# Pair products laid sample by row with VectorE's 32x32 transposes, in a recommendation model on one core

## What was changed

The regroup on TensorE and the copies around it go. Once both unit banks of a tile hold their products, VectorE turns them with 32x32 transposes straight from PSUM into rows, which now hold one sample a partition. Each transpose writes 32 columns of which m are wanted; the next in the same group writes over the rest, so 13 steps follow one another, each waiting for the one before (the first is two instructions, the others take two values of m at once). The stack is now done by tile with 3 transposes (6 a part, in place of 8), one ScalarE copy and one VectorE subtraction. The units of a tile are free for the next pairs only when all of its transposes are done. The places of the second tile's steps are later: its flips stand before strip 15, 16 or 17 in place of 14 (16 in the first part), its stack at strip 21, 22 or after the last one. The rows of the index, of the first layer's weights and some early scratch are laid out to match.

```diff
-NEXT_AT = [(6, 8, 9, 10, 11, 12, 14, 14, 15, 16, 17, 18, 19, 19, 20, 21) for _ in PARTS]
-
-NEXT_AT[0] = (9, 10, 12, 13, 14, 15, 16, 16, 17, 18, 18, 19, 20, 20, 21, 22)
+def next_at(number):
+
+    first = (6, 8, 9, 10, 11, 12, 13) if number else (9, 10, 12, 13, 14, 15, 16)
+    at = (16, 15, 15, 16, 16, 17, 17)[number]
+    return first + (at, at, at + 1, at + 2, at + 3, at + 4, at + 6)
...
-    steps = [[s] for s in features(following, 0) + features(following, 1) + regroups(following)] + stacks(following)
+    steps = [one for k in range(2) for one in [[s] for s in features(following, k)] + [stacks(following, k)]]
...
+        products = unit[:, :, 0:UNIT * CATS].rearrange("p u (v m) -> p m u v", m=CATS)
...
-                if kind == "pair" and step[3:] == (0, 1):
+                if kind == "pair" and step[3:] == (1, 1):
+                    tile = now["unit"] // 2
                     dve.wait_ge(unit_done, now["unit"] + 1)
-                    nc.vector.tensor_copy(unit_target(step[2], 0), products[0]).then_inc(even_unit_read, 1)
+                    if tile:
+                        dve.wait_ge(stack_done, tile)
+                    else:
+                        dve.wait_ge(rows_set, 1)
+                    for n, (few, many) in enumerate(zip(SHORT, LONG)):
+                        if n:
+
+                            dve.wait_ge(rows_step, (len(SHORT) - 1) * tile + n)
+                        if n == 0:
+                            for m in (few, many):
+                                final_turn = nc.vector.transpose(rows[:, PLACE[m]:PLACE[m] + J], products[:, m - 1])
+                        else:
+                            step_out = PLACE[many] - PLACE[few]
+                            to = bass.AP(rows[:].tensor, PLACE[few], [[COLUMNS, P], [step_out, 2], [1, J]])
+                            final_turn = nc.vector.transpose(to, products[:, few - 1:many:many - few])
+                        if n < len(SHORT) - 1:
+                            final_turn.then_inc(rows_step, 1)
+                    final_turn.then_inc(rows_made, 1)
...
-                if kind == "pair" and step[3:] == (1, 1):
-                    act.wait_ge(unit_done, now["unit"] + 1)
-                    nc.scalar.activation(unit_target(step[2], 1), products[1], ACT.Copy).then_inc(odd_unit_read, 1)
...
-                            pe.wait_ge((even_unit_read, odd_unit_read)[u], now["unit"] // 2)
-                        if now["stack"] and step[2] == 0:
-
-                            pe.wait_ge(low_y, stack_split(step[1], u))
+                            pe.wait_ge(rows_made, now["unit"] // 2)
+                            if u == 0:
+
+                                pe.wait_ge(low_y, stack_split(now["stack"] - 1))
...
                 if kind == "stack":
-                    if step[2] == 0:
-                        pe.wait_ge(rows_set, 2)
-                        pe.wait_ge(even_bank_read, upto(now["bank"], odd=False))
-                        pe.wait_ge(odd_bank_read, upto(now["bank"], odd=True))
-                    groups = CHUNK // S
-                    cols = (slice(0, HEAD), slice(HEAD, COLUMNS))[step[2]]
-                    height = cols.stop - cols.start
-                    for s in range(S):
-
-                        mm = nc.tensor.transpose(stacks_in[step[2]][0:height, :, s * groups:(s + 1) * groups],
-                                                 rows[:, s, cols], eye[:])
+                    pe.wait_ge(rows_made, now["stack"] + 1)
+                    for k, cols in enumerate(X_COLUMNS):
+                        mm = nc.tensor.transpose(stack_in[0:X_HEIGHTS[k], k, :], rows[:, cols], eye[:])
                     mm.then_inc(stack_done, 1)
```

More of the change, by code:

```diff
@@ L28, with row_of_x @@
 SLOTS = 2
[L31 to L43, removed]
+SHORT, LONG = [2] + list(range(3, 15)), [1] + list(range(15, FEATS))
+ONE = 0
+SHORT_AT, LONG_AT = 1, P
+PLACE = {m: at + sum(group[:n]) for group, at in ((SHORT, SHORT_AT), (LONG, LONG_AT)) for n, m in enumerate(group)}
+SHORT_END, LONG_END = SHORT_AT + sum(SHORT), LONG_AT + sum(LONG)
+COLUMNS = LONG_END + J
+X_COLUMNS = [slice(LONG_AT, LONG_AT + P), slice(LONG_AT + P, LONG_END), slice(ONE, SHORT_END)]
+X_HEIGHTS = [c.stop - c.start for c in X_COLUMNS] + [E]
+def row_of_x(block, row):
     if block == 3:
         return PAIRS + row
-    if block == 2 and row == TAIL:
+    if row >= X_HEIGHTS[block]:
+        return PAIRS + E
+    at = X_COLUMNS[block].start + row
+    if at == ONE:
         return PAIRS + E + 1
[L49 to L58, removed]
+    j = next(m for m in SHORT + LONG if PLACE[m] <= at < PLACE[m] + m)
+    i = at - PLACE[j]
+    return sum(FEATS - 1 - r for r in range(i)) + j - i - 1
+X_ROWS = [row_of_x(block, row) for block in range(4) for row in range(P)]
 FLIPS = [list(range(c, min(c + 4, CATS))) for c in range(0, CATS, 4)]
-REGROUPS = [list(range(q, min(q + 4, TWOS))) for q in range(0, TWOS, 4)]
 FULL = lambda n: [(k, P) for k in range(n)]
@@ L112, in features, with stacks @@
     return [("flip", part, k, 0), ("flip", part, k, 1)] + [("pair", part, k, u, h) for u in range(2) for h in range(2)]
[L115 to L120, removed]
+def stacks(part, k):
+    return [("dense", part)] * (k == 0) + [("stack", part, k)]
 def woven(strips, *inserted):
@@ L144, in first_part @@
     steps += layers[3][0:1] + layers[2][2:3] + layers[3][1:2] + early[4] + layers[3][2:3]
-    steps += features(part, 0) + piece("t3") + features(part, 1) + regroups(part) + sum(stacks(part), [])
+    steps += features(part, 0) + stacks(part, 0) + piece("t3") + features(part, 1) + stacks(part, 1)
     return steps
-NEXT_AT = [(6, 8, 9, 10, 11, 12, 14, 14, 15, 16, 17, 18, 19, 19, 20, 21) for _ in PARTS]
-NEXT_AT[0] = (9, 10, 12, 13, 14, 15, 16, 16, 17, 18, 18, 19, 20, 20, 21, 22)
+def next_at(number):
+    first = (6, 8, 9, 10, 11, 12, 13) if number else (9, 10, 12, 13, 14, 15, 16)
+    at = (16, 15, 15, 16, 16, 17, 17)[number]
+    return first + (at, at, at + 1, at + 2, at + 3, at + 4, at + 6)
+NEXT_AT = [next_at(number) for number in range(len(PARTS) - 1)]
 def out_of(part):
@@ L175 @@
 STEPS += woven(strips_of(PARTS[-1], "t1", "t2", "t3", "t4"), *out_of(PARTS[-1])) + [("out", PARTS[-1])]
-HALVES = {"flip": (range(0, 4), range(4, len(FLIPS))), "regroup": (range(0, 2), range(2, len(REGROUPS)))}
+HALVES = {"flip": (range(0, 4), range(4, len(FLIPS)))}
 KINDS = ("spread", "stack", "acc", "split", "piece", "bank", "unit", "tile", "dense", "out")
@@ L243, in made_at @@
         elif s[0] == "stack":
-            made = ("x", k if s[2] == (k == 2) else None)
+            made = ("x", k if s[2] == 1 else None)
         elif s[0] == "strip":
@@ L253, in upto, with stack_split @@
     return (number + (not odd)) // 2
-def stack_split(part, b):
-    return SO_FAR[STEPS.index(("stack", PARTS[part[0] // CHUNK - 1], b)) + 1]["split"]
+def stack_split(number):
+    return SO_FAR[[n for n, c in enumerate(COUNTS) if c["stack"]][number] + 1]["split"]
 def spread_split(part, m):
@@ L281, in dlrm @@
         feats = sb("feats", [P, GROUPS, S, FEATS])
-        prods = sb("prods", [P, CATS, CHUNK // S])
-        rows = sb("rows", [P, S, COLUMNS])
+        rows = sb("rows", [P, COLUMNS])
         h1 = sb("h1", [P, 2, 8, CHUNK], F32R)
@@ L332, in dlrm @@
         even_bank_read = sem("even_bank_read")
-        even_unit_read = sem("even_unit_read")
+        rows_step = sem("rows_step")
+        rows_made = sem("rows_made")
         tile_flipped = sem("tile_flipped")
@@ L344, in dlrm @@
         odd_bank_read = sem("odd_bank_read")
-        odd_unit_read = sem("odd_unit_read")
         spread_done = sem("spread_done")
@@ L358, in dlrm @@
         wide_x_raw, wide_w_raw = feats_flat[:, 0:B], feats_flat[:, B:B + 512]
-        stacks_in = [unit[:, b].rearrange("p (h w) -> p h w", h=2) for b in range(2)]
+        stack_in = unit[:, 0, 0:3 * P].rearrange("p (k w) -> p k w", k=3)
         out_sums, out_rows = bank[:, 3, 0:CHUNK // P], bank[0:B // P, 2, 0:P]
[L362 to L367, removed]
+        products = unit[:, :, 0:UNIT * CATS].rearrange("p u (v m) -> p m u v", m=CATS)
+        early = gathered[:, 1].rearrange("p c e -> p (c e)")
+        cat, first_row = [early.bitcast(I32)[:, k * TILES * CATS:(k + 1) * TILES * CATS].rearrange("p (t c) -> p t c", c=CATS)
                           for k in range(2)]
+        kept_rows = early[:, 2 * TILES * CATS:3 * TILES * CATS].rearrange("p (t c) -> p t c", c=CATS)
         wide_x, wide_w = wt2[:, 2].rearrange("p a n -> p (a n)"), wt2[:, 1, 1, 0:512]
@@ L417, in dense_made, with bank_copy, tile_columns @@
             return SO_FAR[n + 1]["acc"]
[L419 to L436, removed]
-            if step[2] == 0:
[L438 to L443, removed]
+        def bank_copy(n, slot):
+            c, m = FLIPS[n][0], len(FLIPS[n])
+            return (feats[:, :, :, c:c + m].rearrange("p g s c -> p c s g"),
+                    bank[:, slot, 0:m * P].rearrange("p (c s g) -> p c s g", c=m, s=S))
```

(50 more changed lines are left out.)

## The program it belongs to

```python
fm = emb_table[jnp.arange(26)[None, :], cat_idx]          # (2048, 26, 128), a gather
h = relu(dense_x @ Wd1 + bd1)                             # 13 -> 512
h = relu(h @ Wd2 + bd2)                                   # -> 256
dense = relu(h @ Wdf + bdf)                               # -> 128
Z = jnp.concatenate([fm, dense[:, None, :]], axis=1)      # (2048, 27, 128)
S = jnp.einsum('bie,bje->bij', Z, Z)
iu, ju = np.triu_indices(27, k=1)
x = jnp.concatenate([S[:, iu, ju], dense], axis=-1)       # 351 + 128
x = relu(x @ Wt1 + bt1)                                   # -> 1024
x = relu(x @ Wt2 + bt2)                                   # -> 1024
x = relu(x @ Wt3 + bt3)                                   # -> 512
x = relu(x @ Wt4 + bt4)                                   # -> 256
return sigmoid(x @ Wo + bo)
```

## Baseline

| | |
|---|---|
| time, median of 3 | 616.38 us |
| span of the profiled execution | 615.0 us |
| TensorE matmul busy | 564.8 us (92%) |
| GpSimd busy | 396.9 us (65%) |
| ScalarE busy | 239.6 us (39%) |
| VectorE busy | 214.7 us (35%) |
| chain that ended last | PE 44%, POOL 40%, issue 13% |

### Profiler output for the unedited kernel

One profiled execution on the slowest core, in us unless ns is written; L12 is line 12 of the kernel. 1 busy time (PEld: TensorE's weight loads), 2 busy tenths in 40 slices (PEclk: granted clock), 3 DMA queues, 4 the chain that ended last, 5 costly groups with the idle time before them and its releaser, 6 DMA issues.

```text
span 615.0 us, 18176 instructions
## 1 busy us (share of the span) xinstructions
PE 564.8 (92%) x8145; PEld 538.5 (88%) x8145; DVE 214.7 (35%) x493; ACT 239.6 (39%) x507; POOL 396.9 (65%) x421
## 2 busy tenths in 40 slices
PE   0997269989999899999999999999999999999997
PEld 0675269978899899999999999999999999999997
DVE  6764535632341333232333134133413232213111
ACT  1773524543432343243434243244424342424232
POOL 5777777777777777777777777777777777200000
PEclk9999669999999999999999999999999999999999
DMA  6655647995349343754367434933394437400420
GB/s 128 159 115 120 166 80 228 339 341 125 53 71 309 58 54 55 249 134 56 52 161 223 54 54 75 307 55 53 54 283 98 56 53 205 146 3 1 173 102 2
DMA packets 35604, 77.66 MB, mean 126 GB/s; under 512 B 8140, under 2 KB 24028, under 8 KB 30740
## 3 DMA queue, kind: packets, MB, share of 16 engines
q0 software_dynamic: 13312, 27.29, 27.3%
q1 hardware_dynamic: 21496, 49.01, 23.1%
q10 hardware_dynamic: 720, 0.21, 0.2%
HBM read 68.08 MB, written 8.40 MB: 124 GB/s over the span
## 4 chain that ended last, share of the span: by engine, by line
PE 44%; POOL 40%; issue 13%; DMA 1%; ACT 1%; DVE 1%; DVEq 0%
POOL gathered L510 40%; PE acc L743 36%; PE unit L799 3%; PE bank L782 3%; DMA gathered<-table,row_of 1%; PE bank L757 1%; PE unit L813 1%; ACT feats L679 1%; ACT h L650 0%; DVE feats L518 0%; ACT acc L651 0%; DVE feats L517 0%; ACT h L647 0%; DVE h L572 0%; DVE prods L525 0%
## 5 line engine op out<-in xcount | busy, mean ns | idle before, releaser
L510 POOL DMA_INDIRECT gathered<-table,row_of x416 | 396.2, 952 | 129.7 <-issue 126.5
L743 PE MATMUL acc<-h,wt 128*128 128x256 f32 (+1 forms) x2232 | 299.0, 290 | 2.1 <-DVE h L572 1.7
L743 PEld LDWEIGHTS acc<-h,wt 128*128 128x128 f32 x2232 | 277.9, 191 | 8.5 <-DVE h L572 2.5
L650 ACT ACTIVATE h<-acc,bias 128x256 fp32r<-128x256 f32 (+1 forms) x104 | 51.0, 490 | 236.9 <-PE acc L743 236.9
L572 DVE TENSOR_TENSOR h<-acc,h 128x256 fp32r<-128x256 f32 (+1 forms) x104 | 46.2, 445 | 272.5 <-ACT acc L651 257.9
L743 PE MATMUL acc<-x,wt 126*128 126x256 f32 (+2 forms) x768 | 99.0, 287 | 1.4 <-DVE x L557 1.3
L743 PEld LDWEIGHTS acc<-x,wt 126*128 126x128 f32 (+2 forms) x768 | 95.0, 194 | 2.2 <-DVE x L557 1.7
L782 PE MATMUL bank<-eye,gathered 128*128 128x128 f32 x416 | 53.4, 278 | 15.5 <-ACT feats L679 12.4
L782 PEld LDWEIGHTS bank<-eye,gathered 128*128 128x128 f32 x416 | 46.4, 142 | 19.3 <-issue 15.2
L799 PEld LDWEIGHTS unit<-feats 128*27 128x27 f32 x4096 | 43.8, 106 | 19.5 <-issue 8.2
L799 PE MATMUL unit<-feats 128*27 128x26 f32 x4096 | 52.0, 194 | 9.4 <-issue 7.0
(11 more groups left out here) (49 smaller groups left out, 193.4 us busy)
## 6 DMA issues: line engine op xcount, KB each, us to landing
wt<-split_t SPq DMA_DIRECT2D x21, 1024.0 KB, 6.7
raw<-w_t SPq DMA_DIRECT2D x17, 512.0 KB
split_t<-wt SPq DMA_DIRECT2D x8, 1024.0 KB, 10.4
wt_fourth<-split_t SPq DMA_DIRECT2D x8, 1024.0 KB, 6.0
gathered<-table,row_of POOLq DMA_INDIRECT x416, 3.4
raw<-w_d SPq DMA_DIRECT2D x1, 512.0 KB
feats<-xT SPq DMA_DIRECT2D x4, 104.0 KB
rows<-idx SPq DMA_DIRECT2D x1, 208.0 KB, 2.7
```

The source lines that it names most:

```text
L510: nc.gpsimd.indirect_dma_start(gathered[:, t % SLOTS, c, :], None, table, bass.IndirectOffsetOnAxis(row_of[:, t, c:c + 1], 0)).then_inc(ga ...
L650: nc.scalar.activation(parts[0], source, ACT.Relu, bias=b)
L743: mm = nc.tensor.matmul(result, strip[0:height, a, k, :], given[0:height, b, k, :], start=(n == 0 and (a, b) == (0, 0)), stop=(n == len(bl ...
```

## Measured

The edit cost 4.0% of the run time.

The changed kernel took 639.8 us, the median of four runs (638.32 to 645.32), against 615.91 us before: a ratio of 1.0402, with an interval of 1.0358 to 1.0446. It is about 24 us slower. In this and the later comparisons the ratio is taken over the runs that lie near the fastest of their kernel, so where runs scatter, a median over all can stand apart from it.

What follows compares the result with a forecast made beforehand. TensorE and GpSimd's gathers run nearly level, the gathers setting a floor at the end; little of the gain a part is left, later places save 6 us, the last part's 55 us stay: 616.4 less 5.5 gives 611 us, range 606.5 to 616.5.

Steps and rivals of the forecast that it cites:

- TensorE bounds the woven parts, with about 65.5 us a part: From near 336 us, TensorE's own chain of waits, about 65.5 us a part; GpSimd's gathers nearly level at about 65.
- The change takes 2.1 us a part off TensorE: Per part on TensorE: regroup transposes gone, 1.8 us, and two stack transposes, an estimated 0.3: some 2.1 us.
- 14 transposes take 3.5 us a tile: New VectorE chain per tile: 14 transposes with a wait each, estimated at 0.25 us, 3.5 us in all.
- My rival, a chain of 5.6 us: Transpose with wait 0.4 us: TensorE stalls some 5 us a part, about 620 us; chance of slower by over 0.2%: 0.17.
- About 1 us of waiting at the first tile: After the first tile's pairs one 2.9 us strip hides VectorE's chain; TensorE loses about 1 us a tile there.
- The wait at a part's end, 3.5 us: Before the last part's first strip: about 3.5 us of waiting for the last transposes and the stack.
- The later places save 6 us: Last gather's flips to last part's first strip: 29.3 us shrinks to about 23, with gathers as floor; 6 us saved.
- where I had 23: Forecast distance from the last tile's flips to the last part's first strip: flips, strips, half-pairs and waiting, about 23 us.

## Afterwards

### Why the prediction was wrong

The forecast was 611 us, faster; measured were 639.8 us against 615.9 us. **The main cause:** TensorE, which sets the time in the woven parts, reaches each stack before VectorE's chain of 14 transposes is done, and stands. At the ends of most parts only one or two short strips cover the chain, and after this standing TensorE's clock often drops to half for some 7 us. With the second tile's pairs and stack moved a few places earlier, and nothing else changed, 639.8 us became 623.95 us; with the first tile's stack one strip later as well, the ratio to the kernel before was 0.994 in place of 1.040 (ten runs with a median of 617.4 us). With the places of the change kept and 11 of the 13 steps of the chain left out, and so most of the pair products, the ratio was 0.994 too.

The account of the profiled pair, 28.4 us (that execution was the slowest of the four, with the lowest granted clock, 0.952; the others lost less):

| | us |
|---|---|
| start, to the first strip of t1, with the chain on its path | +3.9 |
| middle: TensorE idle, 10.8 to 29.9 | +19.1 |
| middle: the lower clock (466.4 us busy, against 454.2 for the same instructions with the pairs and stack moved, where the clock was full but for the first 8 us) | +12.1 |
| middle: work taken off TensorE (462.6 to 454.2) | -8.3 |
| the last part's strips, begun at the lower clock | +1.7 |

Step by step:

- **TensorE bounds the woven parts, with about 65.5 us a part.** Right, and this was the step to hold on to: only a wait or work of TensorE could move the end.
- **The change takes 2.1 us a part off TensorE.** Too high. A part's regroup was 1.6 us and its stack went from 1.2 to 1.0, so 1.8 us; over the whole middle, 8.3 us were gained where seven parts at 2.1 would be 14.7. In one part compared alone, at full clock before and with the pairs and stack moved, busy time fell from 65.35 to 64.06 us.
- **14 transposes take 3.5 us a tile.** Right: 3.7 us (from 404.02 to 407.74 in one tile). Of each step of 282 ns the transpose itself is 250 ns (3.38 us for 12). My rival, a chain of 5.6 us, did not occur; the loss came with a chain of the forecast length. The Trainium skill, "VectorE: DVE Perf Modes", in "Rules for kernel authors", advises for chained operations to cut their number rather than their semaphores; the trace agrees, with at most 32 of the 282 ns left for the wait between two steps.
- **About 1 us of waiting at the first tile.** Right: 1.1 to 1.3 us in five of the seven woven parts, 0.8 in the first, none in one.
- **The wait at a part's end, 3.5 us, counted once, for the last part.** This is the first step that failed. It stands at the ends of five of the seven woven parts: 1.2 or 2.2 us for the transposes and 0.8 us for x, some 12 us in all. The diff's places show where: the strips are numbered 0 to 21, so a stack placed at 22 or 23 stands behind the last of them, and only the two short t4 strips, or one, lie between it and the last pairs.
- **The later places save 6 us.** This is the second step that failed, and it gave the forecast its sign. I measured a distance, from the flips behind the last gather to the last part's first strip, and took its shrinking for a saving. It did shrink, from 29.3 to 21.0 us, where I had 23, and nothing was saved. A saving follows only if TensorE stands waiting for the last gather. It did not: before, it waited 2.6 us in all for gathers after the start, which is the most that later places could win of these waits, and after the change the last tile's flips began 35.7 us after its last gather was issued. Moving steps in TensorE's order takes no work off it.
- **The clock was left out.** I took the last part's strips and all others at the full clock of before. After the change TensorE fell to half its clock at four part ends of the profiled execution (near 165, 370, 514 and 585 us) and once inside a part (near 476). With the waits at the part ends filled with useless turns of the identity matrix, the kernel took 633.85 us: slower than before, but 6 us faster than with TensorE standing still.

That the clock falls after standing still, and not for what VectorE does, is shown by this run and by the one with the steps moved, where VectorE did all of its transposes and TensorE's clock stayed full after the start. The Trainium skill, "TensorE: Matmul & The Clock Gate", in "What's actually happening", puts it so: "the default state is throttled, and activity releases the throttle." The rows agree.

### What to carry to other kernels

When a chain moves from the bounding engine to another one, count at every place how much of the bounding engine's work stands between the chain's release and its use, and compare that with the chain's length; one place that is too short recurs in every round. A shorter distance to a floor is a saving only if the profile shows the engine waiting at that floor. On TensorE a wait can cost more than its length: here four of five part ends with 2 to 3 us of waiting were followed by some 7 us at half the clock, which is some 3.4 us of full-clock time each.

### What the runs showed of the hardware that I had not expected

Short waits were enough to lower TensorE's clock, but not each time. Two part ends of the changed kernel, in its timeline, with nearly the same waits:

```profile
368.61 0.55 PE L778 MATMUL unit<-eye,rows 128*128 128x128 f32 x3 [1.24 <-DVE rows L593]
...
370.33 1.78 PE L724 MATMUL acc<-x,wt 128*128 128x256 f32 x9 [0.82 <-DVE x L530]
...
373.47 9.34 PE L724 MATMUL acc<-x,wt 128*128 128x256 f32 x60
...
439.79 0.55 PE L778 MATMUL unit<-eye,rows 128*128 128x128 f32 x3 [1.23 <-DVE rows L593]
...
441.51 1.34 PE L724 MATMUL acc<-x,wt 128*128 128x256 f32 x9 [0.81 <-DVE x L530]
```

After the first the nine matmuls took 1.78 us and the 60 of the next row 9.34; after the second the nine took 1.34 us and the clock stayed full. This goes with the scatter: the changed kernel's four runs had granted clocks of 0.952 to 0.962 and times from 645.3 down to 638.3 us, the lowest clock with the longest time. TensorE's own turns of the identity matrix, of no use to the result, were enough to keep the clock up across such a wait.
